# Turning the context of a perceiver layer on VectorE, in blocks of 32 by 32, instead of on TensorE

### Which function is being tuned?

```python
# x [8, 64, 512], ctx [8, 1601, 512], 16 heads of 32
def xattn(x, ctx, Wq, bq, Wkv, bkv, Wproj, bproj):
    q = (x @ Wq + bq).reshape(B, N, H, hd).transpose(0, 2, 1, 3)
    kv = (ctx @ Wkv + bkv).reshape(B, K, 2, H, hd).transpose(2, 0, 3, 1, 4)
    k, v = kv[0], kv[1]
    attn = softmax(einsum('bhnd,bhkd->bhnk', q * SCALE, k))
    out = einsum('bhnk,bhkd->bhnd', attn, v).transpose(0, 2, 1, 3).reshape(B, N, D)
    return out @ Wproj + bproj

x = x + xattn(layernorm(x), ctx, ...)
x = x + attn(layernorm(x), ...)      # self attention
x = x + ffn(layernorm(x), ...)       # 8 experts, the best 2 of each token
```

### What was edited?

The context is loaded in another layout: partition group g (32 partitions) gets features 128 g to 128 g + 127 of the rows, row j of a block of 32 on partition 32 g + j, so that each of four DMAs moves pieces of 128 floats. A single VectorE transpose, which turns each block of 32 x 32 by itself, then gives a slice k with 128 features on the partitions and all rows of the sub-chunk along the free dimension: on partition 32 g + j feature 128 g + 32 k + j. Wkv is loaded with its rows in the same order (two halves of four DMAs, one half on ScalarE's queue). In the units VectorE writes the turned slice to C_BANK in PSUM, and ScalarE and VectorE split it from there as before; at the start it goes to a buffer in SBUF (cT_raw, in the place of cT_lo), and GpSimd makes some of the low parts. TensorE has no context transposes any more; semaphores and their counts follow.

```diff
--- before.py
+++ after.py
@@ -181,10 +185,14 @@
         Ks0 = late("Ks0", [P, NP, WIDE[0]], FR)
         Vs0 = late("Vs0", [P, CHUNK[0][1], NP, P], FR)
         cT_hi, cT_lo = [None, None], [None, None]
+        cT_raw, at = [None, None], LATE + 4 * (2 * KC * 2 * D + NP * WIDE[0] + CHUNK[0][1] * NP * P)
         for s in (1, 0):
+            size = 4 * KC * (4 - s) * P
+            cT_raw[s] = sb(at + size, f"cT_raw{s}", [P, KC, (4 - s) * P])
+            at += 2 * size
             cT_hi[s] = late(f"cT_hi{s}", [P, KC, (4 - s) * P], FR)
             cT_lo[s] = late(f"cT_lo{s}", [P, KC, (4 - s) * P], FR)
-        raw = [late(f"raw{s}", [P, 4 - s, D]) for s in range(2)]
+        raw = [late(f"raw{s}", [P, (4 - s) * GROUPS, P]) for s in range(2)]
         prep = area(EARLY, 62016)
         x_tok = prep("x_tok", [P, TT, D])
...
@@ -316,18 +327,32 @@
             return [sum(slots[:i]) for i in range(STEPS + 1)]
         def program(block):
-            def load_part(sp, b, c, s):
-                t0, n = SUBS[c][s]
-                full = n if t0 + n < NT else n - 1
+            def load_blocks(sp, b, c, s):
+                t0, _ = SUBS[c][s]
+                valid, _ = sub_cols(c, s)
+                full = valid // BLOCK
                 src = ctx_in[bass.ds(b, 1), :, :].rearrange("a k d -> (a k) d")
-                sp.dma_start(raw[s][:, 0:full, :], src[t0 * P:(t0 + full) * P, :].rearrange("(t p) d -> p t d", p=P)) \
-                    .then_inc(sem(f"raw_in{s}"), 16)
-                if full < n:
-                    sp.dma_start(raw[s][0:TAIL, full, :], src[(t0 + full) * P:CK, :]).then_inc(sem(f"raw_in{s}"), 16)
+                of_group = src[t0 * P:t0 * P + full * BLOCK, :].rearrange("(n j) (g c) -> g j n c", j=BLOCK, g=GROUPS)
+                for g in range(GROUPS):
+                    sp.dma_start(raw[s][g * BLOCK:(g + 1) * BLOCK, 0:full, :], of_group[g]) \
+                        .then_inc(sem(f"raw_in{s}"), 16)
+                if full * BLOCK < valid:
+                    assert valid == full * BLOCK + 1 and t0 * P + valid == CK
+                    sp.dma_start(raw[s][0:P:BLOCK, full, :], src[CK - 1, :].rearrange("(g c) -> g c", g=GROUPS)) \
+                        .then_inc(sem(f"raw_in{s}"), 16)
             def raw_count(b, c, s):
-                return b * 32 + 16 * (c + 1) if s == 0 else b * 48 + (16, 48)[c]
+                return b * 128 + (64, 128)[c] if s == 0 else b * 144 + (64, 144)[c]
+            wkv = Wkv.rearrange("(g k j) n -> g j k n", g=GROUPS, j=BLOCK)
+            def load_wkv(eng, half):
+                cols = slice(D * half, D * half + D)
+                for g in range(GROUPS):
+                    eng.dma_start(Wkv_raw[g * BLOCK:(g + 1) * BLOCK, :, cols], wkv[g][:, :, cols]) \
+                        .then_inc(sem(f"wkv_in{half}"), 16)
             def load_queries(sp, b, half):
                 pairs = slice(4 * half, 4 * half + 4)
...
@@ -349,41 +374,39 @@
             @block.sync
             def _(sp):
-                load_part(sp, 0, 0, 0)
-                wkv = Wkv.rearrange("(k p) n -> p k n", p=P)
-                for k in range(KC):
-                    sp.dma_start(Wkv_raw[:, k, :], wkv[:, k, :]).then_inc(sem(f"wkv_in{k}"), 16)
+                load_blocks(sp, 0, 0, 0)
                 sp.dma_start(bkc[:, :], bkv[0:D].rearrange("(j r) -> r j", r=64), allow_slow_non_contiguous=True).then_inc(sem("bk_in"), 16)
+                load_wkv(sp, 1)
                 sp.dma_start(x_tok[:, :, :], x_rows).then_inc(sem("x_in"), 16)
                 sp.dma_start(Wq_raw[:, :, :], Wq.rearrange("(k p) n -> p k n", p=P)).then_inc(sem("wq_in"), 16)
                 sp.dma_start(bqc[:, :], bq.rearrange("(m p) -> p m", p=P), allow_slow_non_contiguous=True).then_inc(sem("bq_in"), 16)
-                load_part(sp, 0, 0, 1)
-                sp.wait_ge(sem("turned"), KC)
-                load_part(sp, 0, 1, 0)
-                sp.wait_ge(sem("turned"), 3 * KC)
-                load_part(sp, 0, 1, 1)
+                load_blocks(sp, 0, 0, 1)
+                sp.wait_ge(sem("ctx_turned"), KC)
+                load_blocks(sp, 0, 1, 0)
+                sp.wait_ge(sem("ctx_turned"), 2 * KC)
+                load_blocks(sp, 0, 1, 1)
                 sp.wait_ge(sem("q_split"), KC)
                 sp.dma_start(q_dram[0].rearrange("(m p) t -> p m t", p=P), f32(q_hi[:, :, :])).then_inc(sem("q_out"), 16)
                 sp.dma_start(q_dram[1].rearrange("(m p) t -> p m t", p=P), f32(q_lo[:, :, :])).then_inc(sem("q_out"), 16)
                 sp.wait_ge(sem("q_out"), 32)
-                sp.wait_ge(sem("q_zeroed"), 2)
+                sp.wait_ge(sem("zeroed"), 2)
                 load_queries(sp, 0, 0)
                 load_queries(sp, 0, 1)
                 sp.sem_inc(sem("u_free"), 1)
                 def units(b):
-                    sp.wait_ge(sem("turned"), turns_before(b, 0))
-                    load_part(sp, b + 1, 0, 0)
-                    sp.wait_ge(sem("turned"), turns_before(b, 0) + turn_of_ctx(3) + 1)
-                    load_part(sp, b + 1, 0, 1)
-                    sp.wait_ge(sem("turned"), turns_before(b, 0) + turn_of_ctx(7) + 1)
-                    load_part(sp, b + 1, 1, 0)
+                    sp.wait_ge(sem("ctx_turned"), ctx_before(b, 0))
+                    load_blocks(sp, b + 1, 0, 0)
+                    sp.wait_ge(sem("ctx_turned"), ctx_before(b, 0) + KC)
+                    load_blocks(sp, b + 1, 0, 1)
+                    sp.wait_ge(sem("ctx_turned"), ctx_before(b, 1))
+                    load_blocks(sp, b + 1, 1, 0)
                     store_outputs(sp, b, 0)
                     sp.wait_ge(sem("s_made"), pairs_before(b, 1) + 4)
                     load_queries(sp, b + 1, 0)
-                    sp.wait_ge(sem("turned"), turns_before(b, 1) + turn_of_ctx(3) + 1)
-                    load_part(sp, b + 1, 1, 1)
+                    sp.wait_ge(sem("ctx_turned"), ctx_before(b, 1) + KC)
+                    load_blocks(sp, b + 1, 1, 1)
                     sp.wait_ge(sem("s_made"), pairs_before(b, 1) + NP)
                     load_queries(sp, b + 1, 1)
                     store_outputs(sp, b, 1)
...
@@ -401,24 +424,49 @@
                 nc.gpsimd.affine_select(out=ident[:, :], in_=ident[:, :], compare_op=ALU.not_equal, fill=1.0,
                                         base=0, pattern=[[-1, P]], channel_multiplier=1) \
                     .then_inc(sem("ident_ready"), 1)
-                nc.gpsimd.memset(f32(Qs_hi[:, :, :]), 0.0).then_inc(sem("q_zeroed"), 1)
-                nc.gpsimd.memset(f32(Qs_lo[:, :, :]), 0.0).then_inc(sem("q_zeroed"), 1)
-                nc.gpsimd.memset(factor[:, :], 0.0).then_inc(sem("f_zeroed"), 1)
+                nc.gpsimd.memset(f32(Qs_hi[:, :, :]), 0.0).then_inc(sem("zeroed"), 1)
+                nc.gpsimd.memset(f32(Qs_lo[:, :, :]), 0.0).then_inc(sem("zeroed"), 1)
+                nc.gpsimd.memset(factor[:, :], 0.0).then_inc(sem("zeroed"), 1)
+                def wkv_lo(half, k):
+                    cols = slice(D * half, D * half + D)
+                    pool.wait_ge(sem("wkv_hi"), KC * half + k + 1)
+                    nc.gpsimd.tensor_tensor(Wkv_lo[:, k, cols], Wkv_raw[:, k, cols], f32(Wkv_hi[:, k, cols]),
+                                            ALU.subtract).then_inc(sem("wkv_lo"), 1)
+                wkv_lo(0, 0)
+                wkv_lo(0, 1)
+                pool.wait_ge(sem("wkv_lo"), KC)
+                for k in range(KC):
+                    wkv_lo(1, k)
                 pool.wait_ge(sem("wq_hi"), 1)
                 pool.wait_ge(sem("ln_scaled"), 1)
                 nc.gpsimd.tensor_tensor(Wq_lo[:, :, :], Wq_raw[:, :, :], f32(Wq_hi[:, :, :]), ALU.subtract) \
                     .then_inc(sem("wq_lo"), 1)
+                def blocks_lo(n, c, s, k):
+                    _, wide = sub_cols(c, s)
+                    pool.wait_ge(sem("ctx_hi"), n + 1)
+                    nc.gpsimd.tensor_tensor(cT_lo[s][:, k, 0:wide], cT_raw[s][:, k, 0:wide],
+                                            f32(cT_hi[s][:, k, 0:wide]), ALU.subtract).then_inc(sem("ctx_lo"), 1)
+                pool.wait_ge(sem("ctx_lo"), KC)
+                for k in range(KC):
+                    blocks_lo(KC + k, 0, 1, k)
+                for k in range(KC):
+                    blocks_lo(2 * KC + k, 1, 0, k)
                 pool_seam(pool)
                 pool_heads(pool)
                 pool_experts(pool)
             @block.scalar
             def _(act):
-                def ctx_hi(n, acc, c, s, k):
-                    valid, _ = sub_cols(c, s)
-                    act.wait_ge(sem("turned"), n + 1)
-                    nc.scalar.copy(cT_hi[s][:, k, 0:valid], acc[:, 0:valid]) \
-                        .then_inc(sem("turn_hi"), 1)
+                load_wkv(act, 0)
+                def blocks_hi(n, c, s, k):
+                    _, wide = sub_cols(c, s)
+                    act.wait_ge(sem("ctx_turned"), n + 1)
```

(174 more changed lines are left out.)

31 lines of the change are left out of this document (14 added, 17 removed).

### Where does the old version spend its time?

The page is one execution under the profiler, slowest core; times in us unless marked ns, Lnnn a source line. Parts: engine busy times, 40 slices in busy tenths (PEclk is TensorE's granted clock), DMA queues, the critical chain, the costliest instruction groups (busy, mean ns, idle before and its releaser), DMA issues.

```text
span 1373.2 us, 22276 instructions
## 1 busy us (share of the span) xinstructions
PE 1331.0 (97%) x7541; PEld 1157.8 (84%) x7542; DVE 930.4 (68%) x1503; ACT 766.6 (56%) x1338; POOL 114.1 (8%) x93
## 2 busy tenths in 40 slices
PE   8999999999999999999999999998899899999998
PEld 7898988889899898889889989886788778888886
DVE  5566666667666666666756666667588856388885
ACT  6465555565556555556645655555432636478872
POOL 2000000000000000000000000047444130000002
PEclk9999999999999999999999999999999999999999
DMA  5211111110102111101010111193538656399993
GB/s 199 97 54 32 28 45 50 31 46 23 40 25 60 31 29 46 51 27 46 23 50 19 57 31 31 23 212 71 93 78 298 203 204 219 111 344 342 348 351 100
DMA packets 126165, 143.11 MB, mean 104 GB/s; under 512 B 64392, under 2 KB 67848, under 8 KB 126112
## 3 DMA queue, kind: packets, MB, share of 16 engines
q1 hardware_dynamic: 124848, 138.43, 32.9%
q0 software_dynamic: 1280, 4.20, 0.9%
HBM read 122.71 MB, written 19.89 MB: 104 GB/s over the span
## 4 chain that ended last, share of the span: by engine, by line
PE 81%; DVE 11%; issue 4%; ACT 3%; DMA 1%; DVEq 0%; SPq 0%; ACTq 0%
PE ps_scores L155 13%; PE ps_scores L157 13%; PE ps_scores L156 13%; PE ps_out L829 6%; PE ps_turn L817 5%; PE ps_scores L806 5%; PE ps_scores L2168 3%; PE ps_scores L2166 3%; PE ps_scores L2167 3%; PE ps_out L2192 3%; PE ps_out L2194 3%; PE ps_out L2193 3%; PE ps_turn L707 2%; DVE stat L632 2%; DVE PT L641 1%
## 5 line engine op out<-in xcount | busy, mean ns | idle before, releaser
L557 DVE SCALAR_TENSOR_TENSOR Ks<-ps_scores,bkc,Ks 64x384 fp32r<-64x384 f32 (+2 forms) x254 | 160.6, 632 | 143.3 <-ACT Ks L431 140.8
L155 PE MATMUL ps_scores<-cT_hi,Wkv_hi 128*128 128x384 f32 (+2 forms) x504 | 181.9, 361 | 0.0
L519 ACT ACTIVATE Pr<-ps_scores,stat 128x705 f32<-128x705 f32 (+1 forms) x128 | 119.5, 934 | 108.1 <-DVE stat L632 108.1
L157 PE MATMUL ps_scores<-cT_hi,Wkv_lo 128*128 128x384 f32 (+2 forms) x504 | 172.9, 343 | 0.0
L156 PE MATMUL ps_scores<-cT_lo,Wkv_hi 128*128 128x384 f32 (+2 forms) x504 | 172.5, 342 | 0.0
L563 DVE TENSOR_TENSOR Vs<-ps_scores,Vs 128x512 fp32r<-128x512 f32 (+1 forms) x103 | 71.2, 691 | 147.8 <-ACT Vs L435 147.1
L431 ACT ACTIVATE Ks<-ps_scores,bkc 64x384 fp32r<-64x384 f32 (+2 forms) x254 | 149.4, 588 | 39.1 <-PE ps_scores L157 35.5
L155 PE MATMUL ps_scores<-Wkv_hi,cT_hi 128*128 128x512 f32 (+1 forms) x412 | 169.9, 412 | 0.0
L506 ACT CAST PT<-ps_turn 128x512 fp32r<-128x512 f32 (+2 forms) x256 | 110.3, 483 | 105.2 <-PE ps_turn L817 104.3
L157 PE MATMUL ps_scores<-Wkv_hi,cT_lo 128*128 128x512 f32 (+1 forms) x412 | 161.7, 393 | 0.0
L156 PE MATMUL ps_scores<-Wkv_lo,cT_hi 128*128 128x512 f32 (+1 forms) x412 | 161.1, 391 | 0.0
(11 more groups left out here) (397 smaller groups left out, 2496.2 us busy)
## 6 DMA issues: line engine op xcount, KB each, us to landing
wu_raw<-in_L_ffn_W_dram SPq DMA_DIRECT2D x64, 1024.0 KB, 6.7
raw<-in_ctx_dram SPq DMA_DIRECT2D x16, 768.0 KB, 4.6
raw<-in_ctx_dram SPq DMA_DIRECT2D x8, 1024.0 KB, 5.3
raw<-in_ctx_dram SPq DMA_DIRECT2D x8, 512.0 KB
sorted_x<-zeros SPq DMA_DIRECT2D x1, 4096.0 KB, 14.9
sorted_out<-zeros SPq DMA_DIRECT2D x1, 4096.0 KB, 25.2
o_heads<-U SPq DMA_DIRECT2D x56, 64.0 KB, 1.7
oA<-o_heads SPq DMA_DIRECT2D x8, 448.0 KB, 9.4
```

The source lines that it names most:

```text
L155: nc.tensor.matmul(out_ap, sh, mh, start=(i == 0), stop=False)
L157: last = nc.tensor.matmul(out_ap, sl, mh, start=False, stop=(i == len(pairs) - 1))
L519: nc.scalar.activation(Pr[:, i % 2, 0:VALID[c]], S_cols(c, 0, VALID[c], 0 if ctx else i % 2), ACT.Exp, bias=stat[:, 0, c, i:i + 1], accum_ ...
L557: ins = nc.vector.scalar_tensor_tensor(out=Ks[c][64:128, j, o:o + wide], in0=acc[64 * h:64 * h + 64, 0:wide], scalar=bkc[:, j:j + 1], in1= ...
```

### What were the times without the change?

| | |
|---|---|
| time, median of 3 runs | 1374.48 us (1373.85 to 1377.32) |
| span of the profiled execution | 1373.2 us |
| TensorE matmul (PE) busy | 1331.0 us, 97% |
| TensorE weight load (PEld) busy | 1157.8 us, 84% |
| VectorE (DVE) busy | 930.4 us, 68% |
| ScalarE (ACT) busy | 766.6 us, 56% |
| GpSimd (POOL) busy | 114.1 us, 8% |
| DMA packets, bytes | 126165, 143.11 MB |
| granted TensorE clock, mean | 0.997 |

### Faster or slower?

New time over old: 1.0048, so close to no change.

| | before | after |
|---|---|---|
| median, timed side by side | 1374.16 us | 1381.62 us (1378.74 to 1382.84) |
| ratio, 95% interval | | 1.0048 (1.0032 to 1.0065) |
| span of the profiled execution | 1373.2 us | 1376.6 us |

The account below looks back on a forecast made before the run. The prediction took TensorE to bound the attention part, where the change acts. It summed 1374.5 - 44 (transposes removed) + 9 (waits in the units) + 3 (start) = 1342.5 us and forecast 1343 us, range 1328 to 1362.

Parts of the forecast that it names:

- The work removed: Context transposes on TensorE, 400 in the units and 16 at the start: 0.11 us each, 46 us, about 44 us net.
- The size of a block transpose: 128 added on VectorE, each sized like its 128x512 subtractions, 0.68 us, somewhat less for 384 columns: about 80 us in all.
- The way to a slower kernel: Transposes into PSUM near 2 us; VectorE's queue order makes TensorE wait 1 us in most of 144 steps: about 1450 us.
- about 78% there: VectorE's busy share from 100 to 440 us, up from 66%, with some 28 us of block transposes added.
- The waits in the units: TensorE's wait for the probability split grows 0.3 to 0.5 us in three steps per pair of units, about 9 us.
- The start: Before the first K product: 512-byte pieces, four VectorE transposes in a row and weights counted by whole halves delay some 3 us.
- The later loads: Loads after the start have half a unit of time and hide.

### Why was the prediction wrong?

The main cause: the work taken off TensorE was worth what was forecast, but most of it came back as waiting. (A batch is two units, one for each of its two chunks of context rows, and a unit has 9 steps, 0 to 8.) Of 5.7 us less work in a batch only 1.7 us became time, because the change also put VectorE's list into another order around the fifth step (step 4) of each unit, and because the steps around it are paced by ScalarE and VectorE. With only that order put back (in every step the slice is turned ahead of the first K or V split, and its low part is written right behind that split) a batch took 110.4 us instead of 112.4 and the kernel 1364.7 us instead of 1381.6, 0.75% less than the kernel before. On top of that the start lost about 15 us, five times what was forecast.

**The work removed: right.** The prediction had 0.11 us for each of 416 transposes, 44 to 46 us. The busy time of TensorE fell by 41 us. A batch less TensorE's listed waits in it went from 112.8 us (114.13 less 9.6/7, the waits of some seven batches from 60 to 880 us) to 106.9 or 107.4 (112.4 less 38.4/7, or less 34.8/7 without a kind of wait that came only four times): 5.3 to 5.9 us for 52 transposes, against 5.7.

**The size of a block transpose: right.** It was taken as at most 0.68 us and took 0.55 to 0.72 us, depending on its width. The way to a slower kernel that the prediction named, transposes of 2 us that fill VectorE, did not happen: the kernel is slower with VectorE 73% busy from 100 to 440 us (249.21 of 340 us). The prediction said about 78% there, but its own 28 us on top of 224.58 give 74%. Its other half, that the order of VectorE's list makes TensorE wait, did come, in 2 of the 18 steps of a batch and not in most. With all transposes of the units left out a batch still took 111.6 us at best, only 0.8 less than with them.

**The waits in the units: the step that failed.** The prediction had TensorE's waits for the probability split grow by 0.3 to 0.5 us in three steps of a batch, 9 us in all. The waits grew in two steps of a batch, by 2.0 us (16.9/7 against 2.7/7) and 1.3 us (9.5/6 against 1.9/6), and with smaller ones 5.7 less 1.7, so 4.0 us a batch, came back: 28 us in the seven batches that had all their transposes on TensorE. The prediction counted VectorE's work per step and placed the new work in its idle time; it did not follow the order in which VectorE and ScalarE hand work to each other. This is the timeline of the changed kernel in steps 4 to 6 of a first unit (start us, us, what, idle before it):

```profile
222.75 0.69 DVE L633 TENSOR_TENSOR Vs<-ps_scores,Vs 128x512 fp32r<-128x512 f32 x1 [1.67 <-ACT Vs L483]
223.36 0.72 DVE L602 STREAM_TRANSPOSE ps_turn<-raw 128x512 f32<-128x512 f32 x1
223.71 0.99 PE L869 MATMUL ps_out<-PT,Vs 128*128 128x256 f32 x7
224.11 0.59 ACT L548 CAST cT_hi<-ps_turn 128x512 fp32r<-128x512 f32 x1 [1.39 <-DVE ps_turn L602]
...
224.59 1.06 ACT L479 ACTIVATE Ks<-ps_scores,bkc 64x322 fp32r<-64x322 f32 x2
...
225.69 1.12 DVE L627 SCALAR_TENSOR_TENSOR Ks<-ps_scores,bkc,Ks 64x322 fp32r<-64x322 f32 x2 [1.61 <-ACT Ks L479]
...
226.84 0.69 DVE L615 TENSOR_TENSOR cT_lo<-ps_turn,cT_hi 128x512 fp32r<-128x512 f32 x1
227.44 0.41 DVE L748 TENSOR_REDUCE U<-ps_out 128x128 f32<-128x256 f32 x1
227.78 1.08 DVE L700 TENSOR_REDUCE stat<-ps_scores 128x1 f32<-128x896 f32 x1
...
236.84 1.09 PE L869 MATMUL ps_out<-PT,Vs 128*128 128x256 f32 x7 [2.42 <-DVE PT L709]
```

In step 4 VectorE turned the slice only after it had split the V piece. ScalarE, whose next item was the high part of that slice, stood idle 1.39 us for it and came late to the K piece; VectorE in turn idled 1.61 us for ScalarE, and then did the low part of the slice (0.69 us) between the K split and the maximum. The maximum began 4.07 us after the outputs of step 4 (227.78 less 223.71); in the same place of the kernel before it was 2.79 us (214.82 less 212.03). The last line is that kernel's second kind of wait in step 6, from 100 to 850 us:

```profile
212.03 0.98 PE L829 MATMUL ps_out<-PT,Vs 128*128 128x256 f32 x7
212.23 1.06 ACT L431 ACTIVATE Ks<-ps_scores,bkc 64x322 fp32r<-64x322 f32 x2 [1.14 <-PE ps_scores L157]
...
213.33 1.12 DVE L557 SCALAR_TENSOR_TENSOR Ks<-ps_scores,bkc,Ks 64x322 fp32r<-64x322 f32 x2 [1.40 <-ACT Ks L431]
...
214.82 1.08 DVE L632 TENSOR_REDUCE stat<-ps_scores 128x1 f32<-128x896 f32 x1
...
PE ps_out L829 <- DVE PT L645: 1.9, 6, 0.3
```

In the kernel with the old order the same stretch reads as in the kernel before, the transposes notwithstanding, since they stand in the gap behind the probability split:

```profile
221.13 0.68 DVE L615 TENSOR_TENSOR cT_lo<-ps_turn,cT_hi 128x512 fp32r<-128x512 f32 x1
...
221.49 0.99 PE L867 MATMUL ps_out<-PT,Vs 128*128 128x256 f32 x7
...
222.79 1.12 DVE L627 SCALAR_TENSOR_TENSOR Ks<-ps_scores,bkc,Ks 64x322 fp32r<-64x322 f32 x2 [0.97 <-ACT Ks L479]
223.94 0.42 DVE L746 TENSOR_REDUCE U<-ps_out 128x128 f32<-128x256 f32 x1
224.28 1.08 DVE L700 TENSOR_REDUCE stat<-ps_scores 128x1 f32<-128x896 f32 x1
```

From that maximum on TensorE, by the traces, has no say until the outputs of step 6. Maximum, exponential, high and low part of two K pieces, sum and the next maximum follow each other on VectorE and ScalarE in 6.56 us before and 6.86 us after, and 2.2 us more go by to the end of the probability split, while TensorE is through with its shorter matmuls (the K pieces there have 322 columns, not 512). That is the second half of the failed step: from the outputs of step 4 to those of step 6 the kernel before takes 11.54 us, and the kernel with the old order and no transposes on TensorE takes 11.55. In these steps the removed work is worth nothing; the 0.4 us that TensorE waited for the probability split in the kernel before was the sign of it, and the prediction took it for a small price instead of for the end of the gain.

So of the 4.0 us given back, 2.0 are the order (112.4 against 110.4 us). The other 2.0 were not tested, but the times of the steps with the old order put back, read against the kernel before, account for nearly all of them. From the outputs of step 4 to those of step 6 TensorE has eight transposes less in the first unit (0.9 us) and six less in the second (0.7 us), yet the time is 11.55 against 11.54 us and 11.38 against 11.50: some 1.4 us, which stand there as waits of 1.2 and 0.85 us in step 6, against 0.4 and 0.3 before. And from the outputs of step 3 to those of step 4 of the second unit it takes 8.01 us against 7.87, with three transposes less (0.3 us), as TensorE now waits there for the V split: about 0.5 us.

**The clock: not in the prediction.** After some of the 2.4 us waits the granted clock fell to 0.50, which is 1.2 of 2.4 GHz, and the batch took 1.3 us longer (113.7 instead of 112.4). In the profiled run this happened once, at 349 us, where the seven output matmuls took 1.86 us instead of 1.00. Waits of 2.1 us were followed by such a fall in two of six batches with the low split alone put back, and in four of six with the transposes left out. With the old order no wait between the batches' copies is longer than 1.24 us, and no batch of six lost its clock.

**The start: mis-sized.** The prediction had 3 us and named the small pieces, the four transposes in a row and the weights that count only as a whole half. The start cost about 15 us, 10.5 of them (19.57 less 9.03) ahead of the first K product and 4.0 more up to the first outputs of a unit (91.94 us against 77.38).

It missed that the first weights now load from a second queue at the same time as the context: with them put behind the context on one queue, the context landed at 8.5 us instead of 15.2 and the kernel took 1376.2 us, 5 us less. The Trainium skill's page "DMA: Bandwidth & Descriptors" says, in the section on queues, rings and completion order, that each DMA engine takes turns between the queues that have work for it. The trace agrees: beside the weights the context ended 6.7 us later than ahead of them. The size of the pieces alone was worth 2.2 us (context at 13.0 us with 2048-byte pieces).

It also missed that each DMA of the new layout goes to 32 partitions only. In the run with the weights behind the context, the Wkv half (2048-byte pieces to 32 partitions at a time, 9 to 13 us) moved at 199 GB/s, and the x rows (2048-byte pieces to all 128 partitions, 19 to 21 us) at 390 GB/s, the last figure of each line:

```profile
9.00:13.00 4.00, 0.00 (x0) 0.00 (x0) 3.16 (x6) 1.21 (x2) 0.00 (x0) 0.50 1.12 199
19.00:21.00 2.00, 2.00 (x9) 1.60 (x9) 0.00 (x0) 0.33 (x1) 0.00 (x0) 0.93 1.06 390
```

The kernel before loaded context and weights to 128 partitions, at 413 GB/s from 4 to 6 us. No run isolates this. As an estimate from these rates, 2 MB take some 5 us longer at 199 than at 390 to 413 GB/s, which would be most of the 6.6 us by which the first K product was still late (15.67 against 9.03 us) with the weights behind the context.

Three more delays are read from the trace and were not tested. First, of VectorE's four subtractions of the context the two that ran beside GpSimd's subtractions took 1.76 us each and the other two 0.65 and 0.68 us; by the "GPSIMD Engine Reference", section Specifications, in the Trainium skill GpSimd and VectorE share their way to SBUF when VectorE reads two operands there, and the trace agrees with that. GpSimd's own subtraction, for which the first K product waited, took 1.6 us. Second, TensorE, idle from 5.8 to 19.57 us, began with matmuls 0.43 us apart, against 0.23 from 24.8 us on. Third, ahead of the first unit the order of step 4 stands once more: VectorE turns a slice behind its K split, and ScalarE, which splits that slice ahead of the next K piece, waits 1.93 us for it. Here are the kernel after, then before:

```profile
64.42 1.25 DVE L627 SCALAR_TENSOR_TENSOR Ks<-ps_scores,bkc,Ks 64x384 fp32r<-64x384 f32 x2
65.70 0.58 DVE L602 STREAM_TRANSPOSE cT_raw<-raw 128x384 f32<-128x384 f32 x1
66.31 0.51 ACT L469 CAST cT_hi<-cT_raw 128x384 fp32r<-128x384 f32 x1 [1.93 <-DVE cT_raw L602]
...
68.05 1.25 DVE L627 SCALAR_TENSOR_TENSOR Ks<-ps_scores,bkc,Ks 64x384 fp32r<-64x384 f32 x2 [1.77 <-ACT Ks L479]
...
69.35 0.44 PE L159 MATMUL ps_scores<-cT_hi,Wkv_hi 128*128 128x384 f32 x1 [1.26 <-DVE Ks L627]
...
52.77 1.25 DVE L557 SCALAR_TENSOR_TENSOR Ks<-ps_scores,bkc,Ks 64x384 fp32r<-64x384 f32 x2
...
55.20 1.25 DVE L557 SCALAR_TENSOR_TENSOR Ks<-ps_scores,bkc,Ks 64x384 fp32r<-64x384 f32 x2 [0.60 <-ACT Ks L431]
```

A K piece takes 3.6 us there instead of 2.4, and TensorE waits 3.6 us in four waits of a kind that the kernel before does not have. The run with the order put back in the units did not touch this place. The later loads hid, as forecast: from 100 to 850 us no engine is listed as waiting for one.

**The sum.** Seven batches had 40 us less work (52 transposes of 0.11 us each) and gave 28 back, so they won 12; the start lost 15; the rest won 0.6. 1374.2 less 12, plus 15, less 0.6 gives 1376.6 us, and the one fall of the clock in the profiled execution adds 1.3: 1377.9, against 1378.7 measured in it. The other three took 1381.1 to 1382.8 us; how often the clock fell in them was not recorded by batch, so their extra 2 to 4 us stay open.

### What carries over to other kernels?

When work leaves the busiest engine, its gain ends where that engine is paced by the others: look for its short waits in the kernel before, follow the chain of the other engines between two of them, and count the removed work only outside. New work of an engine that is 70% busy is cheap or dear by its place in the list: put it where the engine waits anyway, neither ahead of what another engine needs next nor so late that another waits for it (here the same instructions in two orders differed by 17 us). The first transfer that everything waits for should have the DMA engines to itself; a second queue beside it did not bring the pair any earlier here (both in at 15.2 us with two queues, at 13.5 us with one).

### What did the runs show of the hardware?

- A VectorE transpose of 32 x 32 blocks from SBUF into PSUM took 0.578 us for 128x384 float32 and 0.72 us for 128x512, much like VectorE's subtraction of that size from the same bank (0.554 and 0.69 us).
- 1 MB of context in 512-byte pieces landed at 8.5 us ahead of the weights on one queue and at 15.2 us with 1 MB of weights on another queue; both were issued from 0.8 us on. In 2048-byte pieces beside the weights it was 13.0 us.
- Loads of 2048-byte pieces ran at 199 GB/s to 32 partitions at a time and at 390 GB/s to 128 partitions, in one and the same run.
- A VectorE subtraction of 128x512 float32 with both operands in SBUF took 1.76 us beside a GpSimd subtraction and 0.65 to 0.68 us without one.
- TensorE's record of its clock is not always whole. In the profile of the changed kernel the granted clock reads 1.00 from 19 to 24 us, while the 512-column matmuls start 0.43 us apart; in the profile of the run with the low split put back, with the same start, it reads 0.50 from 10 to 20 us and 0.66 from 20 to 30 us.
